# Second attention of a two-layer kernel: full-width queries, twelve spreading transfers, shifts on ScalarE

## The diff under test

The queries of a batch are taken out of PSUM by one full-width ScalarE instruction (high part, new tile qh) and one full-width VectorE instruction (low part, new tile ql), where there were four narrow ones each. Twelve transfers bring them to their rows of qs: eight on SyncE's queue (the high part twice) and four on GpSimd's queue (the low part). The shifts move from VectorE (two instructions) to ScalarE (four). In the step, queries, rows and the first two maxima come earlier, and score(t + 2, 0) stands ahead of turn_maxima(t + 1).

```diff
+        Q_LD = 16 * 2 * GH
+        Q_LO = 16 * GH
+            qh = [scoped(scope, f"qh{s}", [P, D], F32R) for s in range(2)]
+            ql = [scoped(scope, f"ql{s}", [P, D], F32R) for s in range(2)]
...
@@ SyncE
-            def repeat_high(b):
-                sp.wait_ge(b_qh, GH * (b + 1))
+            def spread_queries(b):
+                q, at = qs[b % SETS], b % 2
+                sp.wait_ge(b_qh, b + 1)
+                if b >= SETS:
+                    sp.wait_ge(b_st, GROUPS * (b - SETS + 1))
                 if b > 0:
-                    sp.wait_ge(b_qd, 16 * b)
-                q = qs[b % SETS]
-                sp.dma_start(q[RD:2 * RD].bitcast(F32), q[0:RD].bitcast(F32)).then_inc(b_qd, 16)
+                    sp.wait_ge(b_qd, Q_LD * b)
+                for part in range(2):
+                    for j in range(GH):
+                        sp.dma_start(q[part * RD:(part + 1) * RD, :, j, :].bitcast(F32),
+                                     qh[at][j * RD:(j + 1) * RD, :].bitcast(F32).rearrange("p (c q) -> p c q", c=GC))\
+                            .then_inc(b_qd, 16)
@@ GpSimd
+            def spread_low(b):
+                pool.wait_ge(b_ql, b + 1)
+                if b >= SETS:
+                    pool.wait_ge(b_st, GROUPS * (b - SETS + 1))
+                if b > 0:
+                    pool.wait_ge(b_qp, Q_LO * b)
+                for j in range(GH):
+                    pool.dma_start(qs[b % SETS][2 * RD:QK, :, j, :].bitcast(F32),
+                                   ql[b % 2][j * RD:(j + 1) * RD, :].bitcast(F32).rearrange("p (c q) -> p c q", c=GC))\
+                        .then_inc(b_qp, 16)
+
             for n, batches in enumerate(GATHERS):
                 for b in batches:
                     for k in range(TOPK):
                         pool.indirect_dma_start(...).then_inc(f_gt[n], 16)
                 if n > 0:
                     spread(n - 1)
+            spread_low(0)
+            spread_low(1)
             for b in range(SETS, B):
+                spread_low(b - 1)
                 spread(b)
+            spread_low(B - 1)
@@ TensorE
             def score(b, u):
                 if u == 0:
                     pe.wait_ge(b_kv, 3 * b + 3)
-                    pe.wait_ge(b_qd, 16 * (b + 1))
-                    pe.wait_ge(b_ql, GH * (b + 1))
+                    pe.wait_ge(b_qd, Q_LD * (b + 1))
+                    pe.wait_ge(b_qp, Q_LO * (b + 1))
...
             def attention_step(t):
-                if t > 0:
-                    turn_sums(t - 1)
-                for u in (2, 3):
+                def pair(u):
                     by_key(t, u)
                     if t + 1 < B:
                         score(t + 1, u)
+
+                pair(2)
                 if t + 2 < B:
-                    turn_rows(t + 2)
-                by_key(t, 4)
-                if t + 1 < B:
-                    score(t + 1, 4)
+                    queries(t + 2)
+                pair(3)
+                if t > 0:
+                    turn_sums(t - 1)
+                pair(4)
+                if t + 3 < B:
+                    turn_rows(t + 3)
+                pair(5)
+                weigh(t, 0)
                 if t > 0:
                     turn_heads(t - 1)
-                if t + 2 < B:
-                    queries(t + 2)
-                by_key(t, 5)
-                if t + 1 < B:
-                    score(t + 1, 5)
-                weigh(t, 0)
-                by_key(t, 6)
-                if t + 1 < B:
-                    score(t + 1, 6)
+                pair(6)
+                pair(7)
                 if t > 0:
                     project(t - 1)
-                by_key(t, 7)
-                if t + 1 < B:
-                    score(t + 1, 7)
                 weigh(t, 1)
+                if t + 2 < B:
+                    score(t + 2, 0)
                 if t + 1 < B:
                     turn_maxima(t + 1)
                 if t + 2 < B:
-                    score(t + 2, 0)
                     score(t + 2, 1)
...
+            turn_rows(2)
+            score(1, 0)
             turn_maxima(0)
-            score(1, 0)
             score(1, 1)
@@ ScalarE
             def query_high(b):
                 act.wait_ge(b_q, b + 1)
+                if b > 1:
+                    act.wait_ge(b_qd, Q_LD * (b - 1))
+                act.activation(qh[b % 2][:], bank[7][:, 0:D], ACT.Copy).then_inc(b_qh, 1)
+
+            def shifts(b):
+                act.wait_ge(b_mt, b + 1)
                 if b >= SETS:
                     act.wait_ge(b_st, GROUPS * (b - SETS + 1))
                 for j in range(GH):
-                    act.activation(qs[b % SETS][0:RD, :, j, :], bank[7][j * RD:(j + 1) * RD, 0:D]
-                                   .rearrange("p (c q) -> p c q", c=GC), ACT.Copy).then_inc(b_qh, 1)
+                    act.activation(qs[b % SETS][QK:P, :, j, :], bank[7][QK:P, D:2 * D]
+                                   .rearrange("p (c q) -> p c q", c=GC), ACT.Copy,
+                                   scale=cst[QK:P, C_JCOL + j:C_JCOL + j + 1]).then_inc(b_sm, 1)
...
+            copy_rows(2)
+            shifts(0)
             for t in range(B):
                 attention_step(t)      # now: query_high after exponential 1, shifts(t + 1) at the end
@@ VectorE
             def query_low(b):
-                q = qs[b % SETS]
-                dve.wait_ge(b_qh, GH * (b + 1))
-                for j in range(GH):
-                    dve.tensor_tensor(q[2 * RD:QK, :, j, :], bank[7][j * RD:(j + 1) * RD, 0:D]
-                                      .rearrange("p (c q) -> p c q", c=GC), q[0:RD, :, j, :].bitcast(F32),
-                                      ALU.subtract).then_inc(b_ql, 1)
+                dve.wait_ge(b_qh, b + 1)
+                if b > 1:
+                    dve.wait_ge(b_qd, Q_LD * (b - 1))
+                dve.tensor_tensor(ql[b % 2][:], bank[7][:, 0:D], qh[b % 2][:].bitcast(F32), ALU.subtract)\
+                    .then_inc(b_ql, 1)
...
-            def shifts(b):
-                dve.wait_ge(b_mt, b + 1)
-                for c in range(GC):
-                    dve.tensor_tensor(qs[b % SETS][QK:P, c],
-                                      over(bank[7][QK:P, D + c * P:D + (c + 1) * P].unsqueeze(1), [P - QK, GH, P]),
-                                      over(cst[QK:P, C_JCOL:C_JCOL + GH].unsqueeze(2), [P - QK, GH, P]), ALU.mult)\
-                        .then_inc(b_sm, 1)
...
             def attention_step(t):
                 if t + 1 < B:
-                    maxima(t + 1, (0, 1))
+                    maxima(t + 1, (2,))
+                if t + 2 < B:
+                    query_low(t + 2)
...
+                if t + 1 < B:
+                    maxima(t + 1, (3, 4))
...
                 if t + 1 < B:
-                    maxima(t + 1, (7,))
-                    split_maxima(t + 1)
-                    shifts(t + 1)
+                    maxima(t + 1, (5, 6, 7))
+                    split_maxima(t + 1)
...
+                if t + 2 < B:
+                    maxima(t + 2, (0, 1))
...
             split_maxima(0)
             combine(2)
             norm_stats(X, 2, 4)
-            shifts(0)
             rows(2)
+            maxima(1, (0, 1))
             for t in range(B):
                 attention_step(t)
```

More of the change, by code:

```diff
@@ L276, in two_layers @@
         b_qd = sem("b_qd")
+        b_qp = sem("b_qp")
         b_ql = sem("b_ql")
@@ L414, in _ @@
                     load_tile(i, 1)
-            def repeat_high(b):
-                sp.wait_ge(b_qh, GH * (b + 1))
-                if b > 0:
-                    sp.wait_ge(b_qd, 16 * b)
-                q = qs[b % SETS]
-                sp.dma_start(q[RD:2 * RD].bitcast(F32), q[0:RD].bitcast(F32)).then_inc(b_qd, 16)
+            def spread_queries(b):
[3 more added lines that the diff above has]
+                    sp.wait_ge(b_st, GROUPS * (b - SETS + 1))
+                if b > 0:
+                    sp.wait_ge(b_qd, Q_LD * b)
[4 more added lines that the diff above has]
+                            .then_inc(b_qd, 16)
             for b in range(B):
-                repeat_high(b)
+                spread_queries(b)
             def load_weights(i, w):
@@ L729, in turn_rows @@
                     pe.wait_ge(b_ts, b)
-                if b > 3:
-                    pe.wait_ge(b_x, b - 3)
+                if b > 4:
+                    pe.wait_ge(b_x, b - 4)
                 for k in range(KC):
@@ L738, in queries @@
                 if b > 0:
-                    pe.wait_ge(b_ql, GH * b)
+                    pe.wait_ge(b_ql, b)
                 if b > 1:
-                    pe.wait_ge(b_sm, GC * (b - 1))
+                    pe.wait_ge(b_sm, GH * (b - 1))
                 for c in range(GC):
@@ L760, in turn_maxima @@
                 pe.wait_ge(b_ms, 2 * b + 2)
-                pe.wait_ge(b_ql, GH * min(b + 2, B))
+                pe.wait_ge(b_ql, min(b + 2, B))
                 for c in range(GC):
@@ L768, in by_key @@
                 if u == 0:
```

(34 more changed lines are left out.)

## What the kernel has to compute

```python
x = x + _L0_xattn_ref(_layernorm(x), ctx, ctx, WQ, WK, WV)
x = x + _L0_ffn_ref(_layernorm(x), ...)                    # 8 experts, top 2
x = x + _L1_xattn_ref(_layernorm(x), ctx, ctx, Wq, Wk, Wv, Wfc, bfc)
x = x + _L1_ffn_ref(_layernorm(x), ...)                    # 64 experts, top 8

def _L1_xattn_ref(q, k, v, Wq, Wk, Wv, Wfc, bfc):
    qh = (q @ Wq.T).reshape(N, S_, HEADS, HEAD_DIM).transpose(0, 2, 1, 3)
    kh = (k @ Wk.T).reshape(N, S_, GROUPS, HEAD_DIM).transpose(0, 2, 1, 3)   # repeated to 32 heads
    vh = (v @ Wv.T).reshape(N, S_, GROUPS, HEAD_DIM).transpose(0, 2, 1, 3)   # repeated to 32 heads
    score = jnp.einsum('bhqd,bhkd->bhqk', qh, kh) / math.sqrt(HEAD_DIM)
    attn = jax.nn.softmax(score, axis=-1)
    out = jnp.einsum('bhqk,bhkd->bhqd', attn, vh)
    return out.transpose(0, 2, 1, 3).reshape(N, S_, EMBED) @ Wfc.T + bfc
```

## Baseline

| what | before |
|---|---|
| median of three runs | 691.03 us |
| the profiled execution: its time, its span | 688.57 us, 686.7 us |
| busy over the span: PE, DVE, ACT, POOL | 85%, 55%, 30%, 9% |
| chain that ended last, by engine | PE 72%, DVE 14%, issue 4%, DMA 4%, ACT 3%, POOL 2% |
| maxima of batches 4, 5 and 6 turned (L763) from | 331.41, 344.89 and 357.68 us |
| landing of the one transfer that repeats a batch's high part | 2.3 us |
| mean granted clock, 290 to 300 us and 330 to 340 us | 0.78 and 1.00 |

### One profiled run, no edit

One profiled execution on the slowest core, in us unless ns is written; L12 is line 12 of the kernel. 1 busy time (PEld: TensorE's weight loads), 2 busy tenths in 40 slices (PEclk: granted clock), 3 DMA queues, 4 the chain that ended last, 5 costly groups with the idle time before them and its releaser, 6 DMA issues.

```text
span 686.7 us, 8448 instructions
## 1 busy us (share of the span) xinstructions
PE 581.4 (85%) x2776; PEld 463.0 (67%) x2776; DVE 375.5 (55%) x787; ACT 208.5 (30%) x411; POOL 62.8 (9%) x74
## 2 busy tenths in 40 slices
PE   5968639898989635688878778999999999999996
PEld 4755339898989632454444546888888888888885
DVE  4875400101010149776875546676777667777775
ACT  4631302222222223555445431222222222222221
POOL 4000720000000075111110010000000000000000
PEclk9985859999999955689999889999999999999999
DMA  9900641636362011000020015433334444333331
GB/s 286 360 1 1 230 178 32 250 135 248 140 252 110 23 41 41 9 9 9 15 79 0 1 37 125 107 107 107 107 111 127 121 119 110 107 107 107 107 108 61
DMA packets 30358, 72.50 MB, mean 106 GB/s; under 512 B 5176, under 2 KB 19895, under 8 KB 29314
## 3 DMA queue, kind: packets, MB, share of 16 engines
q1 hardware_dynamic: 25666, 67.05, 31.1%
q10 hardware_dynamic: 3136, 2.95, 1.3%
q0 software_dynamic: 1536, 2.26, 1.0%
HBM read 61.07 MB, written 12.06 MB: 106 GB/s over the span
## 4 chain that ended last, share of the span: by engine, by line
PE 72%; DVE 14%; issue 4%; DMA 4%; ACT 3%; POOL 2%; SPq 0%; ACTq 0%; POOLq 0%; DVEq 0%
PE bank L886 25%; PE bank L897 13%; PE bank L682 9%; PE bank L693 9%; DVE mxs L1411 2%; PE bank L772 2%; DVE qs L1402 2%; POOL slot_x L487 2%; PE bank L744 2%; PE bank L755 1%; ACT qs L1072 1%; DMA X<-in_x 1%; DVE qs L1427 1%; PE bank L626 1%; DVE X L1385 1%
## 5 line engine op out<-in xcount | busy, mean ns | idle before, releaser
L886 PE MATMUL bank<-xts,pws 128*128 128x512 f32 x792 | 190.3, 389 | 2.8 <-DVE sg L1547 2.8
L886 PEld LDWEIGHTS bank<-xts,pws 128*128 128x128 f32 x792 | 148.5, 188 | 34.5 <-DVE sg L1547 3.7
L897 PE MATMUL bank<-its,pws 128*128 128x512 f32 x396 | 100.4, 389 | 0.6 <-DVE its L1556 0.6
L897 PEld LDWEIGHTS bank<-its,pws 128*128 128x128 f32 x396 | 74.2, 188 | 16.4 <-DVE its L1556 1.0
L682 PE MATMUL bank<-xsT,ew 128*128 128x192 f32 x352 | 73.8, 335 | 5.5 <-DVE xsT L1361 5.5
L693 PE MATMUL bank<-hh,ew 128*128 128x192 f32 x352 | 72.5, 331 | 0.1
L1043 ACT ACTIVATE hh<-bank,ew 128x192 f32<-128x192 f32 x88 | 37.0, 420 | 113.7 <-PE bank L682 113.4
L1126 ACT ACTIVATE pws<-pw 128x768 fp32r<-128x768 f32 x33 | 27.9, 846 | 129.8 <-DMA pw<-in_pairs 129.8
L1506 DVE TENSOR_TENSOR pws<-pw,pws 128x768 fp32r<-128x768 f32 x33 | 31.6, 958 | 65.3 <-ACT pws L1126 65.3
L682 PEld LDWEIGHTS bank<-xsT,ew 128*128 128x128 f32 x352 | 60.6, 195 | 6.6 <-issue 3.5
L1151 ACT ACTIVATE sg<-bank 128x512 f32<-128x512 f32 x66 | 38.8, 590 | 75.9 <-PE bank L886 75.9
(11 more groups left out here) (218 smaller groups left out, 584.3 us busy)
## 6 DMA issues: line engine op xcount, KB each, us to landing
ew<-in_experts SPq DMA_DIRECT2D x8, 2822.5 KB, 9.4
wb<-rwT_d SPq DMA_DIRECT2D x66, 256.0 KB, 4.4
pw<-in_pairs SPq DMA_DIRECT2D x33, 384.0 KB, 3.4
slot_x<-yg SPq DMA_DIRECT2D x1, 3456.0 KB, 12.4
slot_y<-yg SPq DMA_DIRECT2D x1, 3456.0 KB, 22.7
xs<-slot_x SPq DMA_DIRECT2D x8, 128.0 KB, 9.1
slot_y<-ys ACTq DMA_DIRECT2D x8, 128.0 KB, 3.8
qs<-qs SPq DMA_DIRECT2D x8, 128.0 KB, 2.3
```

The lines of the kernel that those rows point to most:

```text
L886: mm = pe.matmul(bank[4 + 2 * n + h][:, :], pws[a][:, w, at:at + P], xts[x][:, k, h * HALF:(h + 1) * HALF], start=(k == 0 and (a, x) == PA ...
L897: mm = pe.matmul(bank[2 * n + h][:, :], pws[a][:, w, at:at + P], its[x][h][:], start=False, stop=stop and (a, x) == PASSES[-1], skip_group ...
```

## Measured

Change in run time: +5.2%.

The changed kernel takes 728.04 us (median of 10 runs, 723.72 to 735.78) against 691.98 us for the kernel before (median of 10, 686.92 to 694.69): 1.0524 times as long, 95% interval 1.0482 to 1.0567. The profiled execution took 734.2 us, with a span of 732.2 us; it is one of the longer ones, and those are the ones with the lower mean granted clock (0.875 in it, 0.896 in the run of 723.72 us).

A forecast was written before the change was run, and what follows sets the result against it. The prediction took the attention's chain of waits through TensorE, ScalarE and VectorE as the bound. 691 us plus 22 for the late start minus 8 from seven steps gave 705; it predicted 704 us, 693 to 715 in 8 cases of 10.

The forecast's parts named there:

- the late start: Attention start: low part of batch 0 waits behind all gathers on GpSimd; first score 23 us later, first by_key 22 us late.
- the steps: Seven attention steps between the first by_key of batch 0 and batch 7: from 14.5 to about 13 us each, 8 us back.
- The mis-sized term: GpSimd's issue of the first low part's transfers: four issues, 5.2 us, at 1.01 us each and 0.30 between.
- the failed step: In each attention step, score(t + 2, 0) waits for the low part's four transfers, holding the step at about 13 us.
- The step of 11 to 11.5 us: Attention step length expected without the transfers, from shorter VectorE work and maxima that run ahead.
- VectorE's relief: VectorE in each attention step: one low part for four, 1.3 us less, and no shifts, 1.4 us less.

## Looking back

### Why the prediction missed

It forecast slower, 704 us with 693 to 715; measured were 728 us. The direction was right, and half of the cause: the late start alone outweighs what the steps were to give back. The other half, the steps, went the other way. The main cause of the outcome is the place of work in in-order instruction streams, twice: the first low parts stand behind the gathers on GpSimd, and the new order of the steps makes TensorE wait and brings its clock down. With the old order of the steps alone put back the kernel takes 710.0 us, 18.0 us less, and with the first low parts sent early as well 691.0 us, 1.0005 times the kernel before.

**The late start: right, and its size nearly.** The prediction said that the low part of batch 0 stands behind all sixteen gathers in GpSimd's order, that the first score therefore comes 23 us late and the first by_key 22 us late. TensorE's wait for that transfer was 21.8 us, the first score came at 273.39 us instead of 254.47 (18.9 us late) and the first by_key 19.65 us late. The mis-sized term was the issue: it was priced at the gathers' 1.01 us with 0.30 between, and a plain transfer on GpSimd's queue took 0.54 us in the median (the first four took 2.28 us together, for 5.2) and 1.8 us to land instead of 2.7. With the low parts of batches 0 and 1 alone sent early the kernel took 712.9 us, 15.1 us less.

**The steps: the failed step.** The prediction said that the steps fall from 14.5 to about 13 us, giving back 8 us, and that the wait for the low part's transfers holds them there. Both were wrong. (The 8 us don't follow from the steps either: seven times 1.5 us would be 10.5, and the sum 702 or 703 us.) The seven steps grew by 20.2 us. The transfers had landed by about 361 us in a step where the score that needs them ran at 364.49 without waiting, and with the twelve transfers kept but the old order of the steps put back, the seven steps took 100.4 us, no more than before. What the prediction passed over is another place in the order. In step t TensorE turns (transposes) the rows of batch t + 3 before the sixth pair of by_key and score, while VectorE forms these rows only behind two maxima and normalise, and normalise needs turn_sums, which TensorE has just done. So TensorE stands 1.8 to 2.0 us in each of four steps. With the rows formed ahead of those maxima and of normalise, and nothing else changed, the kernel took 715.2 us, 12.9 us less, and the seven steps 104.3 us for 121.7. Both orders are in the code, and the wait could be found by walking the two streams side by side. The step of 11 to 11.5 us that the prediction expected without the transfers was reached in no full step: with the old order and the early low parts full steps at full clock took 12.55 us, and TensorE was busy for 10.78 of them.

**The clock: not in the prediction at all.** The sum took TensorE's work as constant. In the fifth of the seven steps the mean granted clock was 0.80 where the kernel before had 1.00, and TensorE was busy for 13.61 us instead of 10.86 with the same 56 matmul instructions. The clock has two levels, 1.2 and 2.4 GHz, and 0.80 is a mean: in such a step the queries, behind a wait of 1.40 us ahead of by_key, took 1.91 us instead of 1.05, and the weigh behind the wait of 1.83 us took 1.93 instead of 1.06. With the rows formed early on VectorE, so that the second wait was gone, the weigh took 1.06 us again and the queries still 1.91, and the clock was 0.88. With seven needless products put into the wait the kernel took 716.5 us, 11.6 us less than without them, though TensorE still had to wait for the rows. That gain is the clock's, and it is most of the 12.9 us that removing the wait gave. The Trainium skill says in "TensorE: Matmul & The Clock Gate", section "What's actually happening", that the throttled state is the default and activity releases the throttle. The traces agree as far as they go: with TensorE idle in the wait the clock in the four steps was 0.59 to 0.80, with TensorE busy in it 0.89 to 1.00.

**VectorE's relief: right in size, worth little.** The prediction counted 1.3 us and 1.4 us less of VectorE a step; it was 2.6 us less (7.99 for 10.62 in the fifth step). With the order of before and the early low parts the fifth step took 12.55 us instead of 13.48, both at full clock, 0.9 us less; a start 2.4 us later and slower first steps took it back.

**Behind the attention** 5.6 us more were spent in the profiled executions, with the work unchanged: from the last by_key on, the first 24 us had a clock of 0.75 (before: 0.86) and the next 25 us one of 0.77 (before: 0.86). That this belongs to the change is not shown. The same stretch took 316.1 us in the kernel before, 317.1 us with the low parts early, 317.9 with the rows early as well, 321.7 with the rows alone early, 322.3 with the old order of the steps, and 320.4 us with the old order and the low parts early, a kernel as fast as the one before.

**What stays open.** With the first low parts and the rows both early, but else the new order, 700.4 us were measured, 9.4 us more than with the old order of the steps and the low parts early. In the fifth step most of the difference is the clock: 13.77 us at 0.88, of which TensorE was busy for 11.92 and idle for 1.85, against 12.55 us at 1.00, busy for 10.78 and idle for 1.77. The idle time is nearly the same, but lies otherwise: 1.40 us of it in one wait for the shifts ahead of by_key with the new order, 0.67 us with the old. A likely source is that behind turn_maxima one score is left for TensorE to do until it needs the shifts, where the old order has two; this is argued from the order and was not tried. Nor were the full-width parts, the transfers and the shifts on ScalarE tried apart from each other, so that a cost of one may hide behind a gain of another. And each profile is one execution: two kernels with the same order in the steps (low parts late and early) had 121.7 and 117.4 us for the seven steps.

### What to carry to other kernels

Where work is handed to another queue or moved within a step, read the order of both streams at that point: the short transfers of the first two low parts, behind sixteen gathers, cost 15 us, and work on TensorE placed ahead of what VectorE has ready by then cost 13 us, while the twelve transfers a step, with the full-width parts that they serve and the moved shifts, left the kernel where it was (1.0005). Price a wait of TensorE by the clock that it brings as well as by its length; where the wait can't be removed, test what filling it gives. And before a wait is counted as the limit of a step, compare when the data lands with when it is first used.

### What the runs showed of the hardware

- A wait of 1.83 us on TensorE in each step, beside one of 1.40 us ahead of the by_key of each batch, went with a mean granted clock of 0.80; with only the second left the clock was 0.88; with the first one filled by fourteen matmul instructions of 1.72 us in all it was 1.00 in two steps and 0.89 and 0.90 in two others. The length of the waits alone didn't tell it: the kernel before had waits of 1.54 and 0.89 us between its fifth step's last products and the next by_key, and its clock was 1.00.
- A plain transfer of 32 KB from SBUF to SBUF took GpSimd 0.54 us to issue and 1.8 us until it landed, no longer than one on SyncE's queue (0.60 and 1.9 us). An indirect gather took GpSimd 1.01 us and 2.7 us. For the share before the first byte the Trainium skill, "DMA: Bandwidth & Descriptors", section "Specifications", has about 1 us on GpSimd's path and 0.6 us on SyncE's; until landing, no such difference was measured here.
- Four ScalarE instructions on 32 partitions by 256 elements, scaled by a column and read from PSUM, took 450 ns each, where the plain copies of the same size took 376 ns in the kernel before, and one on all 128 partitions, also with 256 elements in each, took 383 ns: four times the partitions added 2% to a copy's time. On VectorE the low part took 422 ns on 32 partitions and on 128.
